# VectorE's low halves and results one slot later, the last band's result in three transfers, fewer identity products

### Which function is being tuned?

```python
def _L0_conv_ref(x, w_qkv, w_out, b_out, rel_h, rel_w):       # windows of 8x8 pixels, stride 4: 7x7 windows
    win = x[:, Ai, Aj, :]
    qkv = jnp.einsum('bnwlc,oc->bnwlo', xv, w_qkv)
    ...
    dots = jnp.einsum('bnwlhd,bnwmhd->bnwhlm', q, kk) * scale
    dots = dots + (bias_h + bias_w)[..., None]
    attn = jax.nn.softmax(dots, axis=-1)
    out = jnp.einsum('bnwhlm,bnwmhd->bnwlhd', attn, v).reshape(B, nH, nW, L, C)
    out = jnp.einsum('bnwlc,oc->bnwlo', out, w_out) + b_out
    ...
    res = jnp.zeros_like(x).at[:, Ai, Aj, :].add(out)         # overlapping windows are added up

def _L1_conv_ref(...):    # similarity of all tokens, argmax per row, gather, 7-tap convolution, layer norm, leaky ReLU, mean
    ...

x = x + _L0_conv_ref(_gn(x), ...)      # x: (8, 32, 32, 256) float32, _gn: group norm over 32 groups
x = x + _L1_conv_ref(_gn(x), ...)
return x
```

### What does the change do?

In the loop of VectorE the low half of step t-4 is formed in slot t, behind the maxima of step t, where that of step t-3 stood at the end of slot t; a band's result is copied in the slot after the one in which TensorE starts it. The last slot does both. The last band's result is split at block 4 instead of block 6. Its first half is complete after the second of the band's four steps, is copied between two low halves and moved by SyncE. The second half gathers in the bank of the turned probabilities, which costs TensorE a wait for the copy of step 23; it is copied at once and moved by two DMAs, one of SyncE and one of ScalarE, each with its own semaphore. VectorE's third addition waits for the one, its fourth for the other. The identity products in the transition go from 20, 6, 3 and 10 to 12, 5, 3 and 6.

```diff
--- before.py
+++ after.py
@@ -37,7 +37,7 @@
 LAST_SLOT = ALL_STEPS + NS - 1
 LAST_BAND_STEP = ALL_STEPS - NS
 
-LATE_BLOCK = BANDS - 1
+LATE_BLOCK = BLOCKS // 2
 U_RING = 4
 FIRST_PARTS = [slice(0, 3), slice(3, BANDS)]
 
@@ -331,7 +331,7 @@
             su_bias_cols su_bias_map su_size su_inverse su_scales su_mean su_parts su_row_terms w_split wo_split
             x_0 x_1 x_2 x_3 x_4 x_5 x_6 x_7 xt_ready gn_mean gn_mean_avg gn_var gn_var_avg gn_std gn_coef xn_ready xn_dve
             tok_turned tok_hi tok_ready u_0 u_1 u_2 u_3 u_first pj_ready pj_hi pj_copied pf_ready pf_hi pf_copied s_ready s_sub p_exp v_ready v_copied pt_ready pt_copied
-            p_sum p_inverse p_scaled at_ready at_hi_ready at_lo_ready res_cleared moved_even moved_odd moved_last last_blocks last_copied x_odd x2_ready
+            p_sum p_inverse p_scaled at_ready at_hi_ready at_lo_ready res_cleared moved_even moved_odd moved_last moved_late last_blocks last_copied x_odd x2_ready
             ft_ready feat_act feat_dve nrm_ready nrm_inverse kn_ready knt_ready kn_hi_ready kn_lo_ready hi_ready lo_ready
             su_tap_sel su_term_cols f_mixed_first f_mixed_rest mk_ready mt_hi mt_ready g_ready table_ready g_summed f_hi_ready f_lo_ready
             a_ready a_eq et_ready et_copied count_ready ot_ready y_ready y_std y_rstd z_even z_odd l_ready l_added acc_folded l_summed sum_taken
@@ -451,6 +451,10 @@
                 move(b)
                 if b < 4:
                     spread_taps(b)
+
+            sp.wait_ge(S["last_copied"], 1)
+            at = slice(LATE_BLOCK * L, (LATE_BLOCK + 2) * L)
+            sp.dma_start(res_even[(BANDS - 1) * 16:(BANDS - 1) * 16 + 32, :, at], res_sb[:, 0, at]).then_inc(S["moved_last"], 16)
 
             def mix_tokens(at, ready, signal):
                 sp.wait_ge(*ready)
@@ -696,6 +700,8 @@
                 use = USES[BANDS - 1]
                 if t == LAST_BAND_STEP:
                     pe.wait_ge(S["pj_copied"], use - 1)
+                if t == LAST_BAND_STEP + 1:
+                    pe.wait_ge(S["pt_copied"], ALL_STEPS - 1)
                 at = ring_of(t).start * L
                 for side in range(2):
                     for ci in range(CH):
@@ -711,10 +717,10 @@
                                 block = j + side + p
                                 late = block >= LATE_BLOCK
                                 start = first and (j == 0 and side == 0 or block == LATE_BLOCK and side == 1)
-                                ins = mm(ps[:, V_BANK if late else projection_bank(use), block * L:(block + q - p) * L], w[:, ci, side, :],
+                                ins = mm(ps[:, PT_BANK if late else projection_bank(use), block * L:(block + q - p) * L], w[:, ci, side, :],
                                          of[:, ci, at + p * L:at + q * L], start=start,
-                                         stop=(side == 1 and ci == 1 and k == 2 and (t == ALL_STEPS - 1 or t == ALL_STEPS - 2 and not late)))
-                if t == ALL_STEPS - 2:
+                                         stop=(side == 1 and ci == 1 and k == 2 and (t == ALL_STEPS - 1 or t == LAST_BAND_STEP + 1 and not late)))
+                if t == LAST_BAND_STEP + 1:
                     ins.then_inc(S["pj_ready"], 1)
                 elif t == ALL_STEPS - 1:
                     ins.then_inc(S["last_blocks"], 1)
@@ -749,13 +755,13 @@
             project_out_step(ALL_STEPS - 2)
             project_out_step(ALL_STEPS - 1)
 
-            keep_clock(20)
+            keep_clock(12)
             turn_image(1)
-            keep_clock(6)
+            keep_clock(5)
             average_mean(1)
             keep_clock(3)
             average_var(1)
-            keep_clock(10)
+            keep_clock(6)
             pe.wait_ge(S["xn_ready"], 4)
             pe.wait_ge(S["xn_dve"], 4)
 
@@ -1051,29 +1057,35 @@
                 if t == 0:
                     for n in range(NS):
                         first_low(1, n)
+                if t >= NS:
+                    out_low(t - NS)
+                if t - 1 in RESULT_SLOT:
+                    copy_result(RESULT_SLOT[t - 1], USES[RESULT_SLOT[t - 1]])
                 if t >= 1:
                     invert(t - 1)
                 for band, n in COPIED.get(t, []):
                     projection_low(band, n, USES[band, n])
-                if t >= 3:
+                if t == ALL_STEPS - 1:
+                    invert(t)
                     out_low(t - 3)
                 if t == ALL_STEPS - 1:
-                    invert(t)
-                if t in RESULT_SLOT:
                     copy_result(RESULT_SLOT[t], USES[RESULT_SLOT[t]])
                 rows_of_step(t)
-            for t in range(ALL_STEPS - 3, ALL_STEPS):
-                out_low(t)
+            out_low(ALL_STEPS - 3)
             copy_result(BANDS - 1, USES[BANDS - 1])
+            out_low(ALL_STEPS - 2)
+            out_low(ALL_STEPS - 1)
             dve.wait_ge(S["last_blocks"], 1)
             at = slice(LATE_BLOCK * L, BLOCKS * L)
-            V.tensor_tensor(res_sb[:, 0, at], ps[:, V_BANK, at], bias_map[:, at], ALU.add).then_inc(S["last_copied"], 1)
+            V.tensor_tensor(res_sb[:, 0, at], ps[:, PT_BANK, at], bias_map[:, at], ALU.add).then_inc(S["last_copied"], 1)
 
             dve.wait_ge(moved[0], (BANDS + 1) // 2 * 16)
             for n in range(4):
                 dve.wait_ge(S["x_odd"], n + 1)
                 if n == LATE_BLOCK // 2:
                     dve.wait_ge(S["moved_last"], 16)
+                if n == LATE_BLOCK // 2 + 1:
+                    dve.wait_ge(S["moved_late"], 16)
                 at = slice(2 * n, 2 * n + 2)
                 x = x2[:, at, :].rearrange("p k (a l) -> p k a l", a=A4)
                 V.tensor_tensor(x, res_even[:].rearrange("p a (k l) -> p k a l", k=BLOCKS)[:, at], x, ALU.add).then_inc(S["x2_ready"], 1)
@@ -1289,8 +1301,8 @@
             copy_out(ALL_STEPS - 2)
             copy_out(ALL_STEPS - 1)
             act.wait_ge(S["last_copied"], 1)
-            at = slice(LATE_BLOCK * L, BLOCKS * L)
-            act.dma_start(res_even[(BANDS - 1) * 16:(BANDS - 1) * 16 + 32, :, at], res_sb[:, 0, at]).then_inc(S["moved_last"], 16)
+            at = slice((LATE_BLOCK + 2) * L, BLOCKS * L)
+            act.dma_start(res_even[(BANDS - 1) * 16:(BANDS - 1) * 16 + 32, :, at], res_sb[:, 0, at]).then_inc(S["moved_late"], 16)
 
             norm_std(1)
             apply_norm(1)
```

### What does the profiler show before the change?

The page is one execution under the profiler, slowest core; times in us unless marked ns, Lnnn a source line. Parts: engine busy times, 40 slices in busy tenths (PEclk is TensorE's granted clock), DMA queues, the critical chain, the costliest instruction groups (busy, mean ns, idle before and its releaser), DMA issues.

```text
span 358.1 us, 7338 instructions; the slowest of 8 cores (353.5 to 358.1 us)
## 1 busy us (share of the span) xinstructions
PE 320.4 (89%) x2604; PEld 184.9 (52%) x2604; DVE 268.2 (75%) x628; ACT 262.7 (73%) x777; POOL 243.2 (68%) x266
## 2 busy tenths in 40 slices
PE   4998988997999779899999998999899989997874
PEld 4884665655656556887332344434444435443433
DVE  2688777787788553365999869798889888988774
ACT  1247776876776655216946399999999999999992
POOL 6342876556553543867999606778787878787985
PEclk9999999999999898989999999999999999999999
DMA  6351040431303011103000000000000010000000
GB/s 144 122 108 43 4 46 3 86 56 32 58 0 59 1 31 31 32 0 90 0 0 23 2 0 24 2 22 16 24 15 22 16 24 16 22 17 23 15 4 29
DMA packets 9433, 11.26 MB, mean 31 GB/s; under 512 B 1578, under 2 KB 7604, under 8 KB 9396
## 3 DMA queue, kind: packets, MB, share of 16 engines
q1 hardware_dynamic: 8304, 10.17, 13.5%
q10 hardware_dynamic: 1092, 0.61, 0.7%
HBM read 3.69 MB, written 1.06 MB: 13 GB/s over the span
## 4 chain that ended last, share of the span: by engine, by line
PE 42%; ACT 31%; DVE 20%; DMA 3%; issue 3%
ACT junk L1360 11%; ACT z_ring L1372 8%; PE ps L799 6%; PE ps L678 4%; PE ps L486 4%; ACT big L1256 4%; DVE z_ring L1173 3%; PE ps L488 3%; PE ps L487 3%; DVE big L994 3%; DVE mx L993 2%; PE ps L795 2%; PE ps L493 2%; PE ps L854 2%; ACT big L1245 2%
## 5 line engine op out<-in xcount | busy, mean ns | idle before, releaser
L1520 POOL TENSOR_TENSOR acc<-z_ring,acc 128x512 f32<-128x512 f32 x69 | 87.9, 1273 | 23.0 <-ACT z_ring L1372 16.7
L1173 DVE SCALAR_TENSOR_TENSOR z_ring<-ps,ssq,rows_bc 128x256 f32<-128x256 f32 x208 | 86.3, 478 | 1.8
L1360 ACT ACTIVATE junk<-ps 128x256 f16<-128x256 f32 x208 | 80.7, 460 | 1.1 <-PE ps L857 0.8
L1372 ACT ACTIVATE z_ring<-z_ring 128x1024 f32<-128x1024 f32 x51 | 58.5, 1152 | 0.0
L1360 ACT ACTIVATION_READ_ACCUMULATOR junk<-ps 128x1 f32 x208 | 56.9, 286 | 0.0
L1453 POOL TENSOR_TENSOR big<-big,rz 128x512 f32<-128x512 f32 (+1 forms) x25 | 25.6, 1025 | 42.5 <-DVE rz L1008 42.4
L854 PE MATMUL ps<-big,ot 128*128 128x512 f16 x104 | 39.5, 380 | 7.1 <-DVE z_ring L1173 7.1
L855 PE MATMUL ps<-big,ot 128*128 128x512 f16 x104 | 39.4, 379 | 0.0
L1002 DVE TENSOR_TENSOR big<-ps,big 128x256 f16<-128x256 f32 (+1 forms) x25 | 10.4, 419 | 28.1 <-ACT big L1262 28.1
L1256 ACT ACTIVATE big<-ps 64x512 f32<-64x512 f32 x49 | 28.7, 585 | 3.2 <-PE ps L648 2.9
L1510 POOL TENSOR_TENSOR z_ring<-w_taps,feat 128x512 f32<-128x512 f32 x20 | 27.0, 1374 | 5.8 <-ACT feat L1299 5.8
(11 more groups left out here) (207 smaller groups left out, 814.5 us busy)
## 6 DMA issues: line engine op xcount, KB each, us to landing
z_ring<-z_ring SPq DMA_DIRECT2D x6, 256.0 KB, 4.2
ot_mix<-ot SPq DMA_DIRECT2D x16, 96.0 KB, 2.2
out<-out_sb SPq DMA_DIRECT2D x8, 128.0 KB, 2.1
feat<-in_w_qkv SPq DMA_DIRECT2D x1, 768.0 KB, 8.6
res_even<-z_ring SPq DMA_DIRECT2D x3, 256.0 KB, 4.0
w_taps<-taps_apart SPq DMA_DIRECT2D x12, 64.0 KB, 3.4
res_odd<-z_ring SPq DMA_DIRECT2D x3, 256.0 KB, 4.2
x_pix<-in_x ACTq DMA_DIRECT2D x4, 128.0 KB, 4.8
```

Of the source, the lines that this page charges most:

```text
L1173: last = V.scalar_tensor_tensor(z_ring[:, slot, u, at], ps[:, pair_bank(2 * p + u), at], ssq[:, slot, 2, n:n + 1], rows_bc[:, 0, :], ALU.m ...
L1360: last = A(junk[:, g % 4 * 2 + o, :], ps[:, pair_bank(g), o * C:(o + 1) * C], ACT.Square, accum_out=ssq[:, g // 2 % ZR, 0, n:n + 1])
L1372: A(z, z, ACT.Prelu, alpha=NEG_SLOPE).then_inc(S["l_ready"], 1)
L1520: G.tensor_tensor(acc[:, u, :], *terms, ALU.add).then_inc(S["l_added"], 1)
```

### How long did it take before?

| | |
|---|---|
| measured, 3 runs | 358.33 us median (357.33 to 378.44) |
| profiled execution | 359.85 us, span 358.1 us on its slowest core |
| spans of the cores | 353.5 to 358.1 us, granted clock 1.000 to 0.983 |
| busy: PE, DVE, ACT, POOL | 320.4, 268.2, 262.7, 243.2 us |
| chain that ended last | PE 42%, ACT 31%, DVE 20%, DMA 3%, issue 3% |
| band loop, first scores to last result | 28 to 146 us |
| transition to the second layer | 146 to 165 us |

### What did the forecast say?

The prediction took TensorE to bound the loop once VectorE's wait for ScalarE was gone. From 358.3 us it took 6 (loop), 1.2 (additions) and 0.8 (identity products), giving 350.3, shaded to 351.0 us, range 345.5 to 356.0.

### Did it help?

Faster: a run takes 2.9% less time than it did.

| | before | after |
|---|---|---|
| measured median | 359.81 us (6 runs, 357.33 to 378.44) | 348.73 us (6 runs, 348.17 to 349.37) |
| ratio, 95% interval | | 0.9712 [0.9679, 0.9745] |
| profiled execution, span of its slowest core | 359.85, 358.1 us | 348.62, 346.8 us |
| spans of the cores | 353.5 to 358.1 us | 345.7 to 346.8 us |
| busy: PE, DVE, ACT, POOL | 320.4, 268.2, 262.7, 243.2 us | 314.8, 271.9, 263.2, 243.5 us |

The kernel is 2.9% faster. With the medians of all runs the difference is 11.1 us; with the two profiled spans it is 11.3 us.

The account below looks back on a forecast made before the run.

Parts of the forecast that it names:

- the low half no longer holds back the next maxima: Band loop: VectorE waits for ScalarE's high half before the next maxima, 28.1 us over 25 slots; the change removes this.
- ring: Band loop: low half, maximum, subtraction, exponential, copies and high half follow in a closed cycle, about 3.93 us per slot.
- TensorE is what bounds the opened loop: Band loop after the change: TensorE's pieces set the time, about 98 us over 25 slots against 114 us.
- the loop's term: Band loop, 28 to 142 us: 6 of 16 us won, about 2.3 in the last slots without projections.
- danger: Loop: later inverse and fewer identity products idle TensorE, its clock halves more often, the gain cancels; time 359 us.
- The transition's 1.2 us for two additions that leave the path: Transition: with three transfers, two of four additions (2.50 us together) leave the path, saving about 1.2 us.
- The transfers' duration: Transition: the last transfer still starts near 146.6 us and lands 3.8 us later.
- The 0.8 us for fewer identity products: Transition: six products instead of ten end near 160.3, not 161.88 us; up to 1.6 us, none at full clock, 0.8 counted.
- the sum: Whole kernel: 358.3 - 6 - 1.2 - 0.8 = 350.3 us, shaded to 351.0.
- The chance of 0.52: Whole kernel: chance given to faster by over 2%, beside 0.45 for within 2% and 0.03 for slower by over 2%.

### Why was the prediction right in its direction and cause, and which terms were off?

**The main cause: the low half no longer holds back the next maxima. This was right.** The prediction said that in each slot of the loop VectorE waits for ScalarE's high half before it starts the next slot's maxima, and that this closes a ring of about 3.93 us a slot. VectorE's idle time before its low halves was 28.1 us before and is 2.0 us after. With the low half alone formed one slot later the kernel took 348.89 us against 358.31 us, a ratio of 0.974, where moving the copy of a band's result as well gave 0.975 and the whole change 0.971; their intervals overlap. With only that copy moved it took 356.93 us, and the idle time stayed 26.9 us. With VectorE's loop put back and all else changed it took 357.15 us.

**TensorE is what bounds the opened loop. This was right too.** In a middle slot the chain after the change consists of TensorE alone, 3.36 us from one slot's scores to the next. Slot by slot on cores at full clock, 10 of the 24 distances from scores to scores became shorter, by 7.9 us together, one grew by 0.14 us, and 13 stayed within 0.1 us: there TensorE had set the slot before too, so most of VectorE's 28.1 us had been idle time that cost nothing. On cores whose granted clock was 1.00 throughout (core 3 before, core 1 after; us, PE, PEld, DVE, ACT, POOL busy, PEclk, DMA share, GB/s), TensorE's busy time is nearly the same, and only the loop around it is shorter:

```profile
26.00:142.00 116.00, 102.28 (x1517) 65.89 (x1516) 83.04 (x180) 80.78 (x166) 64.71 (x88) 1.00 0.19 34
```

```profile
27.00:135.00 108.00, 101.71 (x1519) 65.84 (x1518) 83.40 (x181) 80.96 (x166) 64.73 (x88) 1.00 0.21 37
```

About 14 us of pauses before became 6 us.

**The size of the loop's term was too small.** The prediction took TensorE's work in the loop as 98 us and let 6 of the 16 us above that be won. The loop from the first scores to the end of the last result went from 118.6 to 108.7 us on the profiled cores: 9.9 us. Two parts make it up. On cores at full clock it fell from 116.3 to 108.8 us, 7.5 us. The other 2.4 us are TensorE's clock: on the core profiled before, it ran in part at the lower of its two levels, 1.2 instead of 2.4 GHz, after slots with pauses (one of 1.93 us ended at 120.36 us, and the clock was low from 120.8 to 124.2 us; three of 0.5, 0.9 and 0.7 us lay between 130.0 and 134.4 us, and it was low from 134.4 to 137.9 us):

```profile
110.00:120.00 10.00, 8.03 (x134) 5.48 (x132) 7.63 (x19) 7.28 (x16) 4.54 (x7) 1.00 0.28 38
120.00:130.00 10.00, 9.64 (x143) 6.42 (x143) 5.21 (x12) 5.63 (x12) 5.07 (x7) 0.83 0.13 28
130.00:138.00 8.00, 5.88 (x64) 3.52 (x64) 3.76 (x11) 5.25 (x12) 4.94 (x9) 0.79 0.01 1
```

In the changed kernel the loop has a granted clock of 1.00, and takes 108.8 us on all eight cores, where it took 116.3 to 118.7 before. The metric is the slowest core, so the end of this scatter counts in full. The prediction named the clock only as a danger (less work for TensorE, a time of 359 us); in the loop it went the other way: the pauses became shorter and the clock stayed up. It is shown that the scatter went with the low half's move alone (108.2 us on all cores). In the profiled executions of the three kernels with the low half in its old place 15 of 24 cores lost clock in the loop, in the five with it moved none of 40. That the shorter pauses kept the clock up is read from the traces and was not tried by itself.

**The result one slot later adds nothing beside the low half.** Alone, moving the copy of a band's result gave 0.4%. With the low half moved as well, the loop took 108.9 us at full clock, with the low half alone 108.2 us. While VectorE waits for a result, TensorE is the busy engine, and VectorE would otherwise wait for the scores: with the copy in its old place some 8 us more of waiting for results replace some 9 us of waiting for scores.

**The transition's 1.2 us for two additions that leave the path failed.** The prediction looked at the DMA's landing as the release of VectorE's additions, as the chain before showed it (landing at 150.56 us, additions from 150.58). It missed that GpSimd's four additions to the same tensor ended at 150.41 us: two chains had ended together, and the change shortened one. The two rows of the kernel before (from its chain of waits and from GpSimd's timeline):

```profile
146.77 3.79 DMA res_even<-z_ring
```

```profile
144.43 5.98 POOL L1467 TENSOR_TENSOR x<-res_odd,x_pix 128x512 f32<-128x512 f32 x4 [4.96 <-DMA res_odd<-z_ring]
```

After the change the last transfers land by 139.2 us, but GpSimd's fourth addition ends at 141.20, and VectorE's third, which it delays, at 141.75; VectorE's fourth can only follow. The additions of both engines now overlap and slow each other: one of VectorE's took 0.68 us alone and 1.77 us (median of the four) when they overlapped GpSimd's, and GpSimd's four took 6.87 instead of 5.98 us. From the start of the copy of the last result to the end of VectorE's additions it took 7.0 us before and 6.6 us after (means of the eight cores): about 0.5 us was won instead of 1.2. With VectorE's additions held back until GpSimd's were done, they took 2.50 and 5.96 us again, and the stretch 7.1 us; the kernel took 348.80 us, too near to 348.73 to tell apart. With two of GpSimd's additions given to VectorE the stretch took 5.9 us and the kernel 347.62 us, about 1.2 us less: the gain that the prediction had booked was there behind GpSimd.

The Trainium skill, "SBUF — State Buffer", section "SBUF: two separate sides", states that VectorE with two inputs from SBUF and a GpSimd instruction that reads SBUF contend for one pair of ports, held for a whole instruction while the other waits. The trace agrees: on each of the eight cores of the changed kernel each of VectorE's first three additions, begun beside one of GpSimd's, ends 0.55 us behind the end of that one, however early it began, and GpSimd's third and fourth take 1.97 to 2.00 us instead of 1.5 (137.34 to 139.27 and 139.27 to 141.20 us from end to end on the profiled core). The two take turns, all but a small part: such a turn, with one addition of each, takes 1.93 us, where the two durations alone add up to 2.2.

**The transfers' duration was also off.** The prediction let the last transfers take 3.8 us, as a transfer of 64 KB issued by ScalarE took before beside one of 192 KB (3.5 to 3.8 us over the eight cores). Two of 64 KB landed in 2.7 and 2.9 us on the profiled core, and in 2.4 to 3.6 us over the eight cores; GpSimd's additions still ended later.

**The 0.8 us for fewer identity products is there only where the clock is low.** At full clock the ten products ended at 160.0 us on core 1, when the normalised halves were just ready, so nothing was to be won; on the slowed core they ran on to 161.9 us, 1.7 us after VectorE's half. After the change, on the profiled core, six products ended at 150.45 us at half clock, and the halves were ready at 150.6 us, so nothing waited for them. There the fewer products did save time: from the normalised halves to the first table product the profiled core took 8.4 us before and 7.0 us after. In exchange TensorE now has pauses of 0.8 and 1.3 us while the additions crawl, and on the core profiled after, the clock fell behind them:

```profile
142.00:146.00 4.00, 4.00 (x23) 3.67 (x22) 3.03 (x7) 0.00 (x0) 3.91 (x22) 0.61 0.00 0
146.00:150.00 4.00, 4.00 (x21) 4.00 (x22) 2.00 (x9) 1.14 (x3) 1.49 (x8) 0.54 0.00 0
```

At the low clock the other identity products, which fill the pauses of the normalisation, stood in its way. The chain of waits after runs through them, where it ran through VectorE before:

```profile
143.13 2.14 PE ps L497 x10
145.27 0.86 PE ps L517 x4
146.14 1.49 PE ps L497 x6
147.63 0.66 PE ps L517 x4
```

VectorE had its averages ready at 145.06 and 146.96 us. From the end of the additions to the normalised halves this core took 8.2 us, where a core at full clock took 7.1. So the 0.7 us between the profiled cores are 0.4 us won in the additions, 1.4 won behind the halves and 1.1 lost between them. That core took 21.7 us for the transition, where cores that kept the clock took about 20.8. Low clock in the transition also became more frequent: 9 of 32 profiled cores had it in the four kernels with the old transition, 10 of 16 in the two with the new transition and nothing else added to it, one execution of each. That is the danger which the prediction named, in the transition and not in the loop. All in all the transition and the products gave 0.7 us between the profiled cores and about 1 us when they alone were changed, not 2. What the products give without the three transfers was not tried.

So the sum came near the measured time in part by luck: a loop term that was too small (6 for 9.9 us) and transition terms that were too large (2.0 for 0.7 us) partly cancel. Against the 358.3 us from which the sum started, 9.6 us were won where it booked 8.0. The chance of 0.52 for more than 2% faster was cautious: the loop's shortening was worth more than that alone.

### What carries over to other kernels?

Where an engine that runs its program in order ends each round with a wait for another engine, moving that small piece behind the next round's start opens the ring; 28 us of waiting was worth 7.5 us in the loop at full clock, down to what TensorE's own work allows. When a trace shows one releaser of a wait, look at what else ended just before it (here GpSimd's additions, 0.15 us before the DMA), because what the change can be worth is bounded by the second one unless that gets shorter too. For a metric of the slowest core, read the stage on every core: here 2.4 of 9.9 us were a scatter that went away with TensorE's pauses.

### What did the runs show of the hardware?

Additions of VectorE and GpSimd, both with two operands in SBUF, slowed each other when they ran together: VectorE's from 0.68 to 1.77 us (median of four), GpSimd's four from 5.98 to 6.87 us. They took turns: each addition of VectorE that overlapped one of GpSimd's ended 0.55 us behind that one's end, on all eight cores. In contrast, a memset and small operations of GpSimd on 4 columns left VectorE's at 0.68 us before the change. Two transfers of 64 KB on two queues landed in 2.7 and 2.9 us on the profiled core and in 2.4 to 3.6 us over the eight; beside a transfer of 192 KB one of 64 KB had taken 3.5 to 3.8 us.
